# Second phase of a fused attention, recurrence and routing kernel: ScalarE's order, halves of one product, and where the first normalisation's statistics are taken

### What does this kernel compute?

```python
x = x + _layernorm(attention(_layernorm(x)))       # first phase
x = x + _layernorm(fp8_ffn(_layernorm(x)))         # first phase; its result is "x2"
x = x + _layernorm(hawk_block(_layernorm(x)))      # second phase; result "x3"
x = x + _layernorm(routed_expert(_layernorm(x)))   # second phase

def hawk_block(x, ...):                            # HID = 256, 4 taps
    xn = rmsnorm(x, gamma1); z = xn @ W_in.T; gate, xc = split(z)
    xc = causal_conv(xc, conv_w) + conv_b
    forget, inp = split(xc @ W_gates.T + b_gates)
    alpha = exp(-8 * softplus(forget_base) * sigmoid(forget))
    beta = sqrt(1 - alpha ** 2 + 1e-6)
    h = linear_recurrence(alpha, beta * sigmoid(inp) * xc)
    x = x + (gelu(gate) * h) @ W_out.T
    xn2 = rmsnorm(x, gamma2); mgate, mx = split(xn2 @ W_grow.T)
    return x + (gelu(mgate) * mx) @ W_shrink.T
```

### What was edited?

ScalarE takes the statistic of h's sum as four squares with a running sum, in place of VectorE's statistics. ScalarE's order is new: 1 - alpha squared and its square root come before the tanh of inp, each set of function tables is loaded by hand, and the four affine copies into zx go to the iteration's end. GpSimd gives up 1 - alpha squared and takes three products of 128x4 from VectorE. The `gh` product is done in two halves, and PE's product with W_out goes over the first half's rows first. VectorE's STT for u goes behind the statistics of x3. The statistics of x2 of batches 1 to 12 are taken by VectorE within the first phase's last batch, and their roots by GpSimd in one go, as operations of 128x48, behind its work of that batch.

```diff
+    def x2_stats(dve, b):
+        wait(dve, sems["x2_step"], 10 * (b + 1))
+        raw_stats(nc, bn_x2[b % 2], lambda c: x_all[:, b, c * D:(c + 1) * D], s["stat_x2_raw"], C)
+        wait(dve, s["stat_x2_raw"], C * (b + 1))
+        for c in range(C):
+            nc.vector.bn_aggr(mv_x2[:, b, c, :], bn_x2[b % 2][:, c, :]).then_inc(s["stat_x2"], 1)
+    def roots(gp, b, n):
+        wait_apart(gp, s["stat_x2"], C * (b + n), past_wait)
+        TT(r(2), var, const(0), ALU.pow).then_inc(q, n)
+        TS(r(0), var, EPS, None, ALU.add).then_inc(q, n)
+        TT(r(3), mean, const(2), ALU.mult).then_inc(q, n)
+        wait_apart(gp, q, at + 3 * n, past_wait)
+        TT(r(1), r(0), const(0), ALU.pow).then_inc(q, n)
+        wait_apart(gp, q, at + 4 * n, past_wait)
+        TT(r(3), r(3), r(1), ALU.mult).then_inc(q, n)
# tensor
-            wait(pe, s["gh_ready"], b + 1)
-            natural(bank_o, gh, w["out"], s["wout_ps"])
+            for k in range(2):
+                wait(pe, s["gh_ready"], 2 * b + k + 1)
+                for c in range(C):
+                    mm = nc.tensor.matmul(bank_o[:, c * D:(c + 1) * D], gh[:, k, c * P:(c + 1) * P], w["out"][:, k, :],
+                                          start=(k == 0 and c == 0), stop=(k == 1), skip_group_check=True)
# scalar, in its new order (i-1: batch b of the recurrence, i-2: batch of h's sum)
...
+            for c in range(C):
+                A(xn2[:, c * D:(c + 1) * D], zx[par][:, c * D:(c + 1) * D], ACT.Square, accum_out=h_sum[:, c:c + 1])\
+                    .then_inc(s["stat_h"], 1)
...
             A(beta, alpha, ACT.Square).then_inc(s["sq_ready"], 1)
             A(xT, bank_t[:, :], ACT.Copy, scale=consts["gamma1"][:, 0:1]).then_inc(s["xT_ready"], 1)
-            for c in range(C):
-                A(zx[(par + 1) & 1][...], x_all[...], ACT.Identity, ...)
+            A(beta, beta, ACT.Copy, bias=1.0, scale=-1.0).then_inc(s["om_ready"], 1)
+            A(beta, beta, ACT.Sqrt, bias=consts["tiny"][:, 0:1]).then_inc(s["beta_ready"], 1)
+        nc.scalar.preload_act_table_set("gelu_and_others")
             # tanh of inp, xn2T, xc_pad, conv as before
-            A(beta, beta, ACT.Sqrt, bias=consts["tiny"][:, 0:1]).then_inc(s["beta_ready"], 1)
             # gelu of mg, h4T, gelu of gate as before
+        nc.scalar.preload_act_table_set("exp_and_others")
+            for c in range(C):
+                A(zx[(par + 1) & 1][...], x_all[...], ACT.Identity, ...)
# vector
-            raw("h", "h", chunk(zx[par]))
-            aggregate("h", "h", b)
-        if live(i, 1):
-            raw(f"x2_{par1}", "x2", x_chunk(b))
-            aggregate(f"x2_{par1}", "x2", b)
+        if live(i, 1) and i + 1 >= EARLY:      # EARLY = NB - 3
+            x2_stats(dve, i + 1)
-            TT(top[:, 4, :], top[:, 3, :], top[:, 3, :], ALU.mult).then_inc(q, 1)
...
+            # u's STT (L1018), now behind the statistics of x3
-            TT(top[:, 5, :], top[:, 4, :], stats["y"][1][:, :, 1], ALU.mult).then_inc(q, 1)
-            TS(rs["y"][:, 0, :], top[:, 5, :], EPS, None, ALU.add).then_inc(q, 1)
+        if 14 <= u < 13 + EARLY:               # early pieces, first phase's last batch
+            x2_stats(dve, u - 13)
# pool
+            if b == 0 or b >= EARLY:
+                roots(gp, b, 1)
-            TT(r[:, 0, :], mv[:, :, 0], mv[:, :, 0], ALU.mult).then_inc(q, 1)
-            TT(r[:, 1, :], r[:, 0, :], mv[:, :, 1], ALU.add).then_inc(q, 1)
+            TS(r[:, 0, :], h_sum[:, :], 1.0 / D, None, ALU.mult).then_inc(q, 1)
-            TS(beta, beta, -1.0, 1.0, ALU.mult, ALU.add).then_inc(s["om_ready"], 1)
+            TT(top[:, 4, :], top[:, 3, :], top[:, 3, :], ALU.mult).then_inc(q, 1)
+            TT(top[:, 5, :], top[:, 4, :], stats["y"][1][:, :, 1], ALU.mult).then_inc(q, 1)
+            TS(rs["y"][:, 0, :], top[:, 5, :], EPS, None, ALU.add).then_inc(q, 1)
-            TT(gh, h, gate_g[(par + 1) & 1], ALU.mult).then_inc(s["gh_ready"], 1)
+            for n in range(2):
+                TT(gh[:, n, :], h[:, n, :], gate_g[(par + 1) & 1][:, n, :], ALU.mult).then_inc(s["gh_ready"], 1)
# build, GpSimd: behind its part of the first phase's last batch
             att["last"](gp, att["pool"], early)
+            layer1["early_roots"](gp)
             att["tail"](gp, att["pool"], NB)
```

More of the change, by code:

```diff
@@ L673, in attention_phase, with hawk_moe_phase @@
     return {"tensor": tensor, "scalar": scalar, "vector": vector, "pool": pool, "first_stats": first_stats, "load_x": load_x, "sync": sync, "tail": tail,
-            "iterate": iterate, "last": last, "k_stacks": k_stack, "v_pad": v_pad, "probs": probs, "zn": zn, "q_parts": q_parts, "stack_dmas": STACK_DMAS}
-def hawk_moe_phase(nc, ctx, sems, psum, x_all, slots, padded, acc_y, spare, w, consts, out, NB, T):
+            "iterate": iterate, "last": last, "k_stacks": k_stack, "q_stacks": q_stack, "v_pad": v_pad, "probs": probs, "zn": zn, "q_parts": q_parts, "stack_dmas": STACK_DMAS}
+def hawk_moe_phase(nc, ctx, sems, psum, x_all, slots, padded, acc_y, spare, ahead, w, consts, out, NB, T):
     C = T // P
@@ L697, in hawk_moe_phase @@
     xc_pad = padded[:, 0:T + TAPS - 1]
-    stats = {n: (sb(f"bn_{n}", [P, C, 6]), sb(f"mv_{n}", [P, C, 2])) for n in ("h", "t", "x3", "y")}
-    stats["x2_0"], stats["x2_1"] = [(sb(f"bn_x2_{k}", [P, C, 6]), sb(f"mv_x2_{k}", [P, C, 2])) for k in range(2)]
-    rs_x2 = [sb(f"rs_x2_{k}", [P, 4, C]) for k in range(2)]
+    stats = {n: (sb(f"bn_{n}", [P, C, 6]), sb(f"mv_{n}", [P, C, 2])) for n in ("t", "x3", "y")}
+    h_sum = sb("h_sum", [P, C])
+    EARLY = NB - 3
+    bn_x2 = [sb(f"bn_x2_{k}", [P, C, 6]) for k in range(2)]
+    mv_x2 = ahead[:, 0:NB * C * 2].rearrange("p (b c s) -> p b c s", b=NB, c=C)
+    rs_x2 = ahead[:, NB * C * 2:NB * C * 6].rearrange("p (n b c) -> p n b c", n=4, b=NB)
     rs = {n: sb(f"rs_{n}", [P, 3, C]) for n in ("h", "t", "x3", "y")}
@@ L716, in hawk_moe_phase @@
              "forget_ps tanf_ready alpha_ready sq_ready om_ready beta_ready inp_ps inp_tanh u_ready xs_ready h_ready "
-             "gh_ready z3_ready wout_ps xh_ready stat_h_raw stat_h rs_h_step xn2_ready xn2T_ps xn2T_ready "
+             "gh_ready z3_ready wout_ps xh_ready stat_h rs_h_step xn2_ready xn2T_ps xn2T_ready "
              "mg_ps mg_ready mx_ps grown_ready shrink_ps t_ready stat_t_raw stat_t rs_t_step tn_ready x3_ready "
@@ L730, in hawk_moe_phase @@
     BANK_Y = [("y", -4, s["y_ready"], 1, 1), ("shrink", -3, s["t_ready"], 1, 1)]
+    def x2_stats(dve, b):
[5 more added lines that the diff above has]
+    def roots(gp, b, n):
+        TT, TS = nc.gpsimd.tensor_tensor, nc.gpsimd.tensor_scalar
+        q, at = s["rs_x2_step"], 5 * b
+        mean, var = mv_x2[:, b:b + n, :, 0], mv_x2[:, b:b + n, :, 1]
+        r = lambda k: rs_x2[:, k, b:b + n, :]
+        const = lambda k: consts["pow"][:, k:k + 1, :].to_broadcast([P, n, C])
+        wait_apart(gp, s["stat_x2"], C * (b + n), past_wait)
[6 more added lines that the diff above has]
+        TT(r(3), r(3), r(1), ALU.mult).then_inc(q, n)
     def tensor(pe, i, par):
@@ L780, in tensor @@
             b = i - 2
-            wait(pe, s["gh_ready"], b + 1)
             wait(pe, s["xh_ready"], b)
-            natural(bank_o, gh, w["out"], s["wout_ps"])
+            for k in range(2):
[3 more added lines that the diff above has]
+                                          start=(k == 0 and c == 0), stop=(k == 1), skip_group_check=True)
+            mm.then_inc(s["wout_ps"], 1)
         if live(i, -3):
@@ L810, in tensor @@
             b = i - 4
-            wait(pe, s["route_step"], 8 * b + 3)
+            wait(pe, s["route_step"], 5 * b + 3)
             wait(pe, s["count_step"], 2 * b)
@@ L844, in scalar @@
             wait(act, s["top_step"], 2 * (b + 1))
-            wait(act, s["route_step"], 8 * b)
+            wait(act, s["route_step"], 5 * b)
             A(exps[:, :, :], shifted[:, :, :], ACT.Exp).then_inc(s["exps_ready"], 1)
@@ L860, in scalar @@
                   scale=consts["k_half"][:, n:n + 1]).then_inc(s["alpha_ready"], 1)
+        if live(i, -2):
+            b = i - 2
+            wait(act, s["xh_ready"], b + 1)
+            wait(act, s["xn2T_ps"], b)
+            wait(act, s["rs_h_step"], 2 * b)
+            for c in range(C):
+                A(xn2[:, c * D:(c + 1) * D], zx[par][:, c * D:(c + 1) * D], ACT.Square, accum_out=h_sum[:, c:c + 1])\
+                    .then_inc(s["stat_h"], 1)
+        if live(i, -1):
+            b = i - 1
             wait(act, s["alpha_ready"], 2 * (b + 1))
@@ L869, in scalar @@
             b = i - 1
-            wait(act, s["rs_x2_step"], 5 * (b + 1))
-            wait(act, s["t_ready"], b - 1)
-            wait(act, s["xn2_ready"], b - 1)
-            for c in range(C):
-                A(zx[(par + 1) & 1][:, c * D:(c + 1) * D], x_all[:, b, c * D:(c + 1) * D], ACT.Identity,
-                  bias=rs_x2[(par + 1) & 1][:, 3, c:c + 1], scale=rs_x2[(par + 1) & 1][:, 1, c:c + 1])\
```

(115 more changed lines are left out.)

5 lines of the change are left out of this document (removed).

### What does the profiler show before the change?

The page is one execution under the profiler, slowest core; times in us unless marked ns, Lnnn a source line. Parts: engine busy times, 40 slices in busy tenths (PEclk is TensorE's granted clock), DMA queues, the critical chain, the costliest instruction groups (busy, mean ns, idle before and its releaser), DMA issues.

```text
span 1410.3 us, 26184 instructions
## 1 busy us (share of the span) xinstructions
PE 1216.0 (86%) x8688; PEld 504.3 (36%) x8688; DVE 1164.5 (83%) x2518; ACT 945.8 (67%) x1638; POOL 831.3 (59%) x1068
## 2 busy tenths in 40 slices
PE   1789999999999999999999999558989989989963
PEld 0223333333333333333333323224455545545542
DVE  2868999999999999999998996443898888899764
ACT  1268788878878788787887778445666575665630
POOL 5304636646646746656565465444678787777664
PEclk7589999999999999999999999778999999999976
DMA  1121111111101101101100100000000000000000
GB/s 54 46 82 43 34 37 43 35 36 43 40 30 44 41 28 43 43 28 40 43 31 29 36 12 2 0 0 1 1 16 9 8 8 16 8 8 16 8 8 22
DMA packets 52516, 37.87 MB, mean 27 GB/s; under 512 B 8864, under 2 KB 51744, under 8 KB 52384
## 3 DMA queue, kind: packets, MB, share of 16 engines
q1 hardware_dynamic: 52384, 36.22, 8.0%
HBM read 6.31 MB, written 4.19 MB: 7 GB/s over the span
## 4 chain that ended last, share of the span: by engine, by line
PE 41%; DVE 19%; POOL 14%; issue 13%; ACT 8%; SPq 3%; DMA 0%; POOLq 0%; ACTq 0%; DVEq 0%
PE bank L201 9%; PE bank L182 9%; DVE neg_max L487 8%; PE bank_pair L744 5%; PE bank_pair L169 4%; PE bank L228 3%; SPq L633 3%; PE bank L210 3%; ACT probs L377 2%; PE bank L235 2%; PE bank_pair L804 2%; POOL probs L1173 2%; PE bank L752 1%; DVE y_q L468 1%; POOL x_all L1167 1%
## 5 line engine op out<-in xcount | busy, mean ns | idle before, releaser
L487 DVE TENSOR_REDUCE neg_max<-bank_pair 128x2 f32<-128x1024 f32 x512 | 610.7, 1216 | 87.9 <-PE bank_pair L169 85.8
L377 ACT ACTIVATE probs<-bank 128x512 f32<-128x512 f32 x1024 | 569.3, 598 | 165.4 <-PE bank L182 163.0
L182 PE MATMUL bank<-q_stack,k_stack 50*128 50x512 bf16 x1024 | 352.2, 387 | 30.5 <-ACT probs L377 22.8
L201 PE MATMUL bank<-probs,v_pad 128*32 128x256 f32 x4096 | 331.7, 394 | 0.4 <-issue 0.2
L169 PE MATMUL bank_pair<-k_stack,q_stack 48*128 48x512 bf16 x1024 | 292.0, 395 | 34.4 <-DMA k_stack<-k_parts 18.0
L182 PEld LDWEIGHTS bank<-q_stack,k_stack 50*128 50x128 bf16 x1024 | 79.4, 93 | 274.5 <-ACT probs L377 234.1
L201 PEld LDWEIGHTS bank<-probs,v_pad 128*32 128x32 f32 x4096 | 83.0, 108 | 166.8 <-issue 160.3
L744 PE MATMUL bank_pair<-probs,w_gates 128*128 128x512 f32 x256 | 122.5, 624 | 0.8 <-ACT f_bf L334 0.8
L744 PE MATMUL bank_pair<-probs,w_grow 128*128 128x512 f32 x128 | 75.3, 719 | 32.2 <-ACT probs L909 30.1
L559 POOL TENSOR_SCALAR tiny<-mv_b 128x4 f32<-128x4 f32 x16 | 4.0, 252 | 163.7 <-DVE mv_b L52 163.7
L514 POOL TENSOR_TENSOR q_rest<-q_rest,q_parts 128x512 f32<-128x512 f32 x16 | 20.2, 1266 | 119.3 <-ACT q_rest L323 119.3
(11 more groups left out here) (246 smaller groups left out, 2287.7 us busy)
## 6 DMA issues: line engine op xcount, KB each, us to landing
q_stack<-q_parts SPq DMA_DIRECT2D x384, 32.0 KB
k_stack<-k_parts SPq DMA_DIRECT2D x384, 32.0 KB
x_all<-in_z_dram SPq DMA_DIRECT2D x16, 256.0 KB, 3.1
out_dram<-x_all SPq DMA_DIRECT2D x16, 256.0 KB, 2.3
q_stack<-max_rows SPq DMA_DIRECT2D x64, 8.0 KB
w_gates<-in_w_gates_dram SPq DMA_DIRECT2D x1, 512.0 KB, 3.7
w_in<-in_w_in_dram SPq DMA_DIRECT2D x1, 256.0 KB, 2.7
w_grow<-in_w_grow_dram SPq DMA_DIRECT2D x1, 256.0 KB, 3.9
```

Of the source, the lines that this page charges most:

```text
L182: nc.tensor.matmul(st_ps[h][:, :], k_stack[par][rows, p, c * P:(c + 1) * P], q_stack[par][rows, p, :], start=True, stop=True).then_inc(s[" ...
L201: mm = nc.tensor.matmul(acc[32 * g:32 * g + 32, cols], v_pad[bpar][:, kc, 4 * a + g, :], probs[:, at + g, cols], start=(t == 0 and kc == 0 ...
L377: nc.scalar.activation(probs[:, 4 * (n % RING) + g, :], st_ps[g % 2][:, :], ACT.Exp, scale=SCALE)\
L487: nc.vector.tensor_reduce(neg_max[j // 4][:, c, j % 4, :], score_ps[c % 2][:, :, :], AX_X, ALU.max, negate=True).then_inc(s["max_read"], 1)
```

### How fast was the old version?

| what | value |
|---|---|
| busy in the whole span, PE / DVE / ACT / POOL | 1216.0 / 1164.5 / 945.8 / 831.3 us |
| busy from 1033 to 1340 us (307 us), PE / DVE / ACT / POOL | 276.88 / 268.69 / 195.07 / 237.88 us |
| period, steady iteration (1138.75 to 1165.47 us) | 26.72 us |
| `gh` on GpSimd, L1173, 128x1024 | 2.36 us |
| statistics of h's sum on VectorE (L47, L52) | 0.87 + 0.38 us |
| statistics of x2 on VectorE (L47, L52) | 0.84 + 0.38 us |
| one power of 128x4 on GpSimd; a product of 128x4 | 1.0; 0.2 us |
| ScalarE, `exps`; two tanh of forget; two exp; square of alpha (L846 to L863) | 0.23; 1.25; 1.51; 1.06 us |
| ScalarE, copy of xT (L867); four affine copies of x into zx (L875) | 0.69; 1.64 us |
| ScalarE, copy of xn2T (L888); copy of xc (L893); two starts of conv (L897, L899) | 0.69; 0.60; 0.77 + 0.69 us |
| ScalarE, square root (L904); gelu of mg, copy of h4T, gelu of gate (L909 to L918) | 1.15; 1.02; 0.59; 1.03 us |
| ScalarE, idle before xT copy / tanh of inp / copy of xc | 0.95 / 1.21 / 2.89 us |
| VectorE, from `h4` scaling's start (L935, 1130.02) to the scans' end (1138.67) | 8.65 us |
| VectorE, from the scans' end to `shifted`'s end (L954, 1141.37) | 2.70 us |
| GpSimd idle in the first phase's last batch, before L559 at 898.93 us | 18.33 us |

### Did it help?

New time over old: 0.9862, so faster.

The changed kernel takes 1393.58 us, the median of 4 runs (1390.41 to 1395.75), against 1413.17 us (1409.59 to 1415.34) for the kernel before, timed beside it: a ratio of 0.9862 with a 95% interval of 0.9832 to 0.9892, or 19.6 us less. The span of its trace is 1394.0 us, 16.3 us less than before; the execution traced is the slowest of the four.

The account below looks back on a forecast made before the run. It took the second phase's chain between GpSimd and VectorE as the bound, then a loop of about 25.8 us with ScalarE first. Gains of 12 us steady and some 8 us filling led to 1392 us, between 1375 and 1413.

Parts of the forecast that it names:

- ScalarE becomes the loop's first half: Second phase: the new loop of about 25.8 us starts with ScalarE's work from `shifted` to the tanh of inp.
- Its first term: Second phase, ScalarE from the end of `shifted` to the end of the tanh of inp: 12.3 to 13.0 us.
- The four squares: Added on ScalarE ahead of the tanh of inp in each second-phase period: at least 1.64 us.
- The collisions of VectorE and GpSimd: Second phase: 1 - alpha squared leaving GpSimd saves about 0.8 us, the add without u's STT beside it another 1.1 us.
- Gain per period: Second phase, steady loop: 0.7 to 0.9 us less than the 26.72 us period.
- The fill: Filling iterations: two powers of about 1 us and a root with table load (2.4 us) leave, three times, some 8 us.
- The roots of 48 columns fall into GpSimd's idle 18.33 us: GpSimd's roots for the batches taken ahead: claimed to fit into its idle stretch of 18.33 us.
- The weak rival of the prediction: GpSimd's powers cost by the element, some 5 us once; no chance of its own, slower overall 0.13.
- 15 periods of gain: Second phase: the gain of 0.7 to 0.9 us repeats in some 15 periods, 12 us.
- The strongest rival, tanh outside gelu's set: ScalarE, second phase: two more table reloads, 2.6 us each period, giving 1435 us; chance of slower overall 0.13.

### Why was the prediction right?

The time forecast was 1392 us, and 1393.58 us came. It rests on parts that were off in both directions, so that the sum came so near is in part luck.

**The main cause.** The steady period fell from 26.72 to 24.93 us (in the mean of eight periods from 27.19 to 24.95 us), and it took both parts of the change. With ScalarE's new order, the halves of `gh` and the other moves alone, the kernel took 1409.48 us (ratio 0.9968) at a period of 27.07 us, since GpSimd's roots of x stood between the `gh` product and xn, and PE waited 2.11 us for xn. With only the statistics and roots taken ahead, it took 1419.95 us (ratio 1.0038) at periods of 26.4 to 28.1 us, since PE waited for the gelu behind ScalarE's late root. In the mean those periods were 27.30 and 27.18 us, as long as before. The two effects on the time add up to +0.06%; together they made -1.38%. Two loops of nearly equal length bound the kernel, and each part shortens only one. The chain of waits of the kernel before passes through both, through ScalarE's root and gelu (L904, L909) in one period and through GpSimd's roots of x (L1115, L1121) in a later one:

```profile
1102.25 1.15 ACT probs L904
...
1104.71 1.03 ACT probs L909
...
1141.11 0.97 POOL rs_x L1115
...
1143.47 1.01 POOL rs_x L1121
```

Within the new order the halves of `gh` are needed as well: with that product whole and everything else as in the change, the period was 27.23 us again.

**"ScalarE becomes the loop's first half": right up to the squares.** The forecast loop went from the routing's `shifted` (the logits less their largest) through all of ScalarE's work up to the tanh of inp, then VectorE's u (that tanh with the convolution), the scaling of h4 (x3 normalised), the taps and the scans. The chain of waits of the changed kernel leaves ScalarE behind the squares and goes through GpSimd's roots of h and t, the add to x and the statistics of x3 to u. ScalarE's way over the square root and the tanh ends 0.2 us before those statistics (1139.04 against 1139.24 us), so the two are tied, and the loop can be measured along the forecast one. Its first term alone was too long: 12.3 to 13.0 us from `shifted` to the end of the tanh, 11.6 us measured (1127.46 to 1139.04). The others held: 2.65 us from u's start to h4's, 2.8 us measured; 8.65 us less up to 1 us from h4 to the scans' end, 7.7 us measured; 2.7 us more to `shifted`, as forecast. The sum was about 25.8 us, and 24.9 us came. The four squares were taken at 1.64 us or more and ended 1.29 us after they began; they bought nothing, though, for with h's statistics back on VectorE the period was 24.92 us.

**The collisions of VectorE and GpSimd: seen rightly, and rightly not priced by themselves.** The scaling of t fell from 1.93 to 1.11 us, and the add to x from 2.19 to 1.26 us. Together that is 1.75 us (1.9 us in the forecast), and the forecast didn't take it for the gain of a period but went by the loop that is left: other ways of the same length had to shorten too. With 1 - alpha squared back on GpSimd the scaling took 1.93 us again and the period 25.79 us: 0.86 us, with the later root in it. What the shorter add is worth alone wasn't tried.

**Gain per period: the step that was mis-sized.** It was put at 0.7 to 0.9 us; 1.8 us came, and the difference is the term just named, ScalarE's stretch from `shifted` to the tanh, taken 0.7 to 1.4 us too long. The gain in eight periods, 17.9 us, has 3.6 us more in it: the forecast took 26.72 us for every period of the kernel before, and two of those eight took 28.6 and 28.5 us. The halves of `gh` have no term in the forecast, whose loop doesn't pass through that product; that loop holds only because of them. With the product whole, the kernel took 1407.22 us at 27.23 us a period. At full clock, in one period, that cost 0.8 us. In the later ones PE idled some 1.90 us instead of 0.95 us ahead of its product with W_out, the granted clock was 0.94 instead of 1.00, and the cost was 2.3 us.

**The fill: about right.** Some 8 us were forecast, 10.2 us came from batch 0 to 3; GpSimd's powers ahead of xn and the root with its table load are gone from the chain there. The forecast's own terms, two powers of 1 us and 2.4 us, three times, would give some 13 us, so its 8 us are a rounder figure than they look. Here too the parts need each other: from batch 0 to 3 the new order alone gained 3.8 us and the roots taken ahead alone 2.6 us.

**"The roots of 48 columns fall into GpSimd's idle 18.33 us": wrong.** The two powers of 128x48 took 8.30 and 8.03 us, where one of 128x4 takes 1.0 us, and the first couldn't start before 883.62 us, when the last statistics were there. The residual work of the first phase queued behind them, its sum on VectorE started at 904.63 instead of 896.82 us, and the second phase's first `gh` was 6.2 us late. The idle time lay behind that residual work in GpSimd's order, and the block went ahead of it. The weak rival of the prediction, 5 us once, was what happened. With the roots of batches 2 to 12 in the next idle stretch the sum started at 898.76 us, the first `gh` 4.4 us earlier, and the kernel took 1386.65 us, though its interval overlaps the changed kernel's.

**15 periods of gain: wrong too.** Batches 13 to 15 keep their roots in the loop. The three periods that hold them took 29.0, 29.1 and 28.8 us. The windows of the changed kernel, one steady stretch and the first late one:

```profile
1103.00:1128.00 25.00, 24.04 (x106) 13.88 (x105) 19.85 (x56) 19.44 (x34) 20.27 (x21) 1.00 0.04 12
1228.00:1257.00 29.00, 24.89 (x89) 14.46 (x89) 19.58 (x53) 18.67 (x31) 19.81 (x26) 0.83 0.04 10
```

A lower granted clock is part of it: 0.87, 0.95 and 0.94 over the three periods themselves. Where the roots of batches 2 to 12 were taken later, the same three periods kept 1.00 and took 27.05, 27.60 and 27.06 us, so 2.1 to 2.7 us of each excess are the roots' place and 1.5 to 2.0 us went with the clock. From batch 11 to the end 5.7 us were given back.

**The strongest rival, tanh outside gelu's set: didn't happen.** ScalarE has three table loads in a steady period, for the root, gelu and exp. The tanh of inp started right behind gelu's load and took 1.26 us. The Trainium skill, ScalarE: Activation LUTs, section "Table sets: the hidden batching unit", lists tanh under the exp and sigmoid sets and leaves it open for gelu's; the trace shows no reload.

So the total came out by terms that cancel: 12 us of steady gain were forecast, 17.9 us came in eight periods and 5.7 us went again; 8 us of fill were forecast and 10.2 us came, less 6.2 us at the start. These are the trace's 16.3 us; the medians differ by 19.6 us, and how the other 3 us lie isn't known.

### What carries over to other kernels?

Where several loops of a software pipeline have nearly one length, price a change by the new longest loop, and time its parts alone as well as together: here one part gained 0.3% alone, the other lost 0.4%, and together they gained 1.4%. Work moved into an idle stretch of an in-order engine has to be put behind the work that others wait for, and its cost at the new size has to be known: here one power over twelve batches' columns cost about eight times one batch's. Look also at how long PE is left waiting, since the clock can take more than the wait itself: 1.5 us a period against 0.8 us with `gh` whole.

### What did the runs show of the hardware?

- A power on GpSimd costs by the element: 1.03 us at 128x4, 7.37 us at 128x44, 8.30 us at 128x48, while a product of 128x48 took 0.26 us. Over the 44 columns between the first and the last that is 0.17 us a column, so of the 1.03 us of a small one some 0.4 us at most are a fixed part that batching can save.
- With `gh` whole, an idle of 1.90 us on PE ahead of the product with W_out went with a granted clock of 0.94 in each period, but the first steady period had 2.03 us of it and 1.00; one of 2.11 us ahead of the transposes of xn, in the run of the order alone, went with 1.00 too. These runs don't tell what makes the difference.
- A square of 128x128 with a running sum takes 0.30 us on ScalarE and 0.19 us to read the sum, and each overlaps the next: four ended within 1.29 us.
